# An LSTM of 192 steps: one semaphore per scan, gate o ahead of f, and one unread 512-column matmul in each step

## The edit

Three things change in the recurrent stage. The i*g product and the f sigmoid count up one semaphore, and the cell scan waits once for it; the reciprocal and the tanh likewise count up one for the output scan. The o gate goes ahead of f, on TensorE and on ScalarE. And in each step, between the recurrent matmuls and the input part, TensorE runs one more matmul, 128x128 fp16 weights against 512 fp16 columns, into bank 6, which nobody reads in this stage.

```diff
@@ semaphores
-            s_zero, s_h16, s_igps, s_fps, s_o, s_sig, s_sigf, s_sigo, s_neg, s_rec, s_ig, s_c, s_tanh, s_hq = (
+            s_zero, s_h16, s_igps, s_fps, s_o, s_sig, s_sigo, s_neg, s_igf, s_c, s_rectanh, s_hq = (
...
+            FILL = 1
@@ VectorE
-                                                     ALU.add, ALU.mult).then_inc(s_ig, 1)
-                            dve.wait_ge(s_sigf, t + 1)
-                            dve.wait_ge(s_ig, t + 1)
+                                                     ALU.add, ALU.mult).then_inc(s_igf, 1)
+                            dve.wait_ge(s_igf, 2 * t + 2)
                             dve.tensor_tensor_scan(cell[:, 1 - p, 0:2 * B], sig_f[:, :, :].rearrange("p b k -> p (b k)"),
                                                    cell[:, p, 1:2 * B + 1], 0.0, ALU.mult, ALU.add).then_inc(s_c, 1)
                             dve.wait_ge(s_neg, t + 1)
-                            dve.reciprocal(mul5[:, :, 3], o_neg[:, :]).then_inc(s_rec, 1)
-
-                            dve.wait_ge(s_rec, t + 1)
-                            dve.wait_ge(s_tanh, t + 1)
+                            dve.reciprocal(mul5[:, :, 3], o_neg[:, :]).then_inc(s_rectanh, 1)
+
+                            dve.wait_ge(s_rectanh, 2 * t + 2)
@@ ScalarE
-                            act.wait_ge(s_fps, t + 1)
-                            act.activation(sig_f[:, :, 1], f_ps[k][:, q * B:(q + 1) * B], ACT.Sigmoid,
-                                           scale=1.0 / WSC).then_inc(s_sigf, 1)
                             act.wait_ge(s_hq, t + 1)
                             act.wait_ge(s_o, t + 1)
                             act.activation(mul5[:, :, 1::3],
                                            o_ps[k][:, q * B:(q + 1) * B].unsqueeze(2).to_broadcast([P, B, 2]),
                                            ACT.Sigmoid, scale=1.0 / WSC).then_inc(s_sigo, 1)
+                            act.wait_ge(s_fps, t + 1)
+                            act.activation(sig_f[:, :, 1], f_ps[k][:, q * B:(q + 1) * B], ACT.Sigmoid,
+                                           scale=1.0 / WSC).then_inc(s_igf, 1)
...
-                                           ACT.Tanh, scale=2.0).then_inc(s_tanh, 1)
+                                           ACT.Tanh, scale=2.0).then_inc(s_rectanh, 1)
@@ TensorE
                             recur(2).then_inc(s_igps, 1)
+                            recur(3).then_inc(s_o, 1)
                             recur(1).then_inc(s_fps, 1)
-                            recur(3).then_inc(s_o, 1)
+
+                            for n in range(FILL):
+                                pe.matmul(bank[6][:, :], wh[0][:, 0:P], wh[1][:, :], start=True, stop=True)
```

More of the change, by code:

```diff
@@ L354, in build @@
             ig_ps, f_ps, o_ps = [bank[0], bank[1]], [bank[2], bank[3]], [bank[4], bank[5]]
-            s_zero, s_h16, s_igps, s_fps, s_o, s_sig, s_sigf, s_sigo, s_neg, s_rec, s_ig, s_c, s_tanh, s_hq = (
-                sem(n) for n in ("s_zero", "s_h16", "s_igps", "s_fps", "s_o", "s_sig", "s_sigf", "s_sigo", "s_neg",
-                                 "s_rec", "s_ig", "s_c", "s_tanh", "s_hq"))
+            s_zero, s_h16, s_igps, s_fps, s_o, s_sig, s_sigo, s_neg, s_igf, s_c, s_rectanh, s_hq = (
+                sem(n) for n in ("s_zero", "s_h16", "s_igps", "s_fps", "s_o", "s_sig", "s_sigo", "s_neg",
+                                 "s_ig_and_f", "s_c", "s_reciprocal_and_tanh", "s_hq"))
             ITER = T // (2 * G)
+            FILL = 1
             b2_raw = lb("b2_raw", [P, NE])
```

## The program it belongs to

```python
xg = jnp.einsum('btd,gd->btg', x, W_ih) + b_ih + b_hh      # x: (8, 192, 128)

def step(carry, xt):
    h, c = carry
    gates = xt + h @ W_hh.T
    i, f, g, o = jnp.split(gates, 4, axis=-1)
    i = jax.nn.sigmoid(i); f = jax.nn.sigmoid(f)
    g = jnp.tanh(g);       o = jax.nn.sigmoid(o)
    c = f * c + i * g
    h = o * jnp.tanh(c)
    return ((h, c), h)
```

## Baseline

| | before |
|---|---|
| time, median of 3 | 786.45 us |
| profiled execution, its own time | 787.26 us |
| its span | 785.4 us |
| mean granted TensorE clock | 0.666 |
| busy: PE / DVE / ACT | 557.4 / 474.4 / 390.8 us |
| recurrent matmuls, 128x8, x2304 | 92.7 us busy, 115.6 us idle before |
| output scan, x192 | 46.4 us busy, 25.4 us idle before |
| cell scan, x192 | 36.8 us busy, 19.7 us idle before |

### Its profile

The page is one execution under the profiler, slowest core; times in us unless marked ns, Lnnn a source line. Parts: engine busy times, 40 slices in busy tenths (PEclk is TensorE's granted clock), DMA queues, the critical chain, the costliest instruction groups (busy, mean ns, idle before and its releaser), DMA issues. The chain is left out here.

```text
span 785.4 us, 18919 instructions
## 1 busy us (share of the span) xinstructions
PE 557.4 (71%) x4711; PEld 429.3 (55%) x4712; DVE 474.4 (60%) x2391; ACT 390.8 (50%) x1620; POOL 182.3 (23%) x352
## 2 busy tenths in 40 slices
PE   4566666666666666666279889898989898860697
PEld 1255555555555555554156566666666666550596
DVE  3455555555555555554518777989898989943242
ACT  3345454554545545455344565656655565450354
POOL 3300000000000000000011544444553635435143
PEclk9655555555555555556685787868878897595699
DMA  4290000000000000000110110101010100001231
GB/s 141 74 297 0 0 0 0 0 0 0 0 0 0 0 0 0 0 0 0 52 58 8 48 34 23 54 2 55 1 55 2 55 1 1 1 1 66 70 91 47
DMA packets 14627, 24.27 MB, mean 31 GB/s; under 512 B 3392, under 2 KB 8640, under 8 KB 14448
## 3 DMA queue, kind: packets, MB, share of 16 engines
q1 hardware_dynamic: 13248, 20.96, 8.6%
q0 software_dynamic: 1184, 2.83, 1.0%
q10 hardware_dynamic: 144, 0.00, 0.0%
HBM read 18.45 MB, written 5.32 MB: 30 GB/s over the span
## 5 line engine op out<-in xcount | busy, mean ns | idle before, releaser
L494 PE MATMUL bank<-h,wh 128*128 128x8 f16 x2304 | 92.7, 171 | 115.6 <-DVE h L436 115.6
L494 PEld LDWEIGHTS bank<-h,wh 128*128 128x128 f16 x2304 | 76.3, 105 | 135.6 <-DVE h L436 135.6
L481 PE MATMUL bank<-xn_in,wi 128*128 (+1 forms) x392 | 120.3, 401 | 3.0 <-PEq L150 3.0
L450 ACT ACTIVATE sig_ig<-bank 128x16 f32<-128x16 f32 x192 | 35.5, 185 | 148.5 <-PE bank L494 148.5
L481 PEld LDWEIGHTS bank<-xn_in,wi 128*128 128x128 f32 x392 | 98.6, 311 | 4.6 <-issue 4.5
L425 DVE SCALAR_TENSOR_TENSOR cell<-sig_ig 128x8 f32<-128x8 f32 x192 | 32.4, 169 | 112.3 <-ACT sig_ig L450 112.3
L1158 DVE MATCH_REPLACE8 rest<-m,rest 128x192 f32<-128x192 f32 x288 | 95.6, 341 | 0.0
L1153 DVE MAX8 m<-rest 128x8 f32<-128x192 f32 x288 | 83.5, 344 | 0.0
L560 POOL MEMSET ones<- 8x128 f32 x1 | 0.2, 196 | 322.6 <-POOLq L368 322.6
L1210 POOL TENSOR_TENSOR prob<-keep,ex 128x192 f32<-128x192 f32 x96 | 55.6, 594 | 45.8 <-DVE keep L1170 41.4
L436 DVE TENSOR_TENSOR_SCAN h<-mul,add 128x40 f16<-128x40 f32 x192 | 46.4, 242 | 25.4
(11 more groups left out here) (228 smaller groups left out, 1091.3 us busy)
## 6 DMA issues: line engine op xcount, KB each, us to landing
ew<-expert SPq DMA_DIRECT2D x16, 258.0 KB, 2.6
xw<-expert SPq DMA_DIRECT2D x1, 4112.0 KB, 14.2
ew<-expert SPq DMA_DIRECT2D x16, 256.5 KB, 3.2
scr_x<-blank SPq DMA_DIRECT2D x1, 2441.5 KB, 20.7
xs<-scr_x SPq DMA_DIRECT2D x19, 128.5 KB, 2.1
tw<-tokw SPq DMA_DIRECT2D x1, 512.0 KB, 3.7
x_sb<-xT SPq DMA_DIRECT2D x1, 512.0 KB, 4.6
h_in<-txtT SPq DMA_DIRECT2D x1, 512.0 KB, 7.5
```

What stands on the lines that cost most here:

```text
L481: pe.matmul(o, wi[:, j * P:(j + 1) * P], xn_in[:, cols], start=(j != 2), stop=False, skip_group_check=True)
L494: mm = pe.matmul(gate_out(j, k, q * B, (q + 1) * B), wh[w][:, j * P:(j + 1) * P], h16[:, :, part], start=False, stop=False, skip_group_che ...
```

## A guess before measuring

The prediction took a four-engine dependency chain in 192 recurrent steps as the bound, not throughput. From 786.4 us, 23 saved and 3 given back made about 766; a risen clock made about 754; likeliest 756 us, range 744 to 771.

## On the chip

New time over old: 0.9741, so faster.

The changed kernel takes 766.72 us (median of 4, 763.12 to 770.36) against 787.93 us for the kernel before (median of 4). The ratio is 0.9741, 95% interval 0.9696 to 0.9787: 2.6% faster.

A forecast was written before the change was run, and what follows sets the result against it.

The forecast's parts named there:

- Merged waits, 0.12 us a step, 23 us: Recurrent stage, ahead of both scans: one semaphore instead of two removes two long hops, 0.12 us in each of 192 steps.
- The reason given: Ahead of the cell and output scans: with two waits, one seems to cost an issue slot of 0.06 us after its release.
- f behind o, perhaps 3 us lost: Cell scan: f becomes its later operand, which may give back 0.01 to 0.02 us a step, 3 us.
- the prediction's sum at an unchanged clock, 766 us: Whole kernel at the same clock: 23 us saved by merged waits, 3 us perhaps given back, about 766 us.
- The extra matmul fits into TensorE's idle time: TensorE, each recurrent step: 512 columns take 0.43 us, which just fits the 0.60 us idle less the 0.12 saved.
- The clock rises, given 60%, worth 12 us and a microsecond behind the stage: Recurrent stage: wide matmuls lift the granted clock from 0.50; the 0.36 us hop to the sigmoid loses perhaps 0.06 us.
- this case: Recurrent stage: the granted clock doesn't rise from 0.50, and the kernel takes about 766 us.
- The condition: TensorE, recurrent stage: wide full-height matmuls may lift the clock, as a less busy wide-matmul stretch ran at 1.00; 60%.
- The price: Hop from recurrent matmuls to i/g sigmoid: a risen clock takes perhaps 0.06 us off 0.36, 12 us in all.

## Looking back

### Why the prediction was right, and which of its steps failed

**The main cause.** The prediction said 756 us, 744 to 771; measured were 766.72 us, against 787.93 before. The kernel got faster because VectorE's two scans no longer lose 0.06 to 0.07 us each after their last operand. In each of the 192 steps of the LSTM, one scan computes the new cell state from the i*g product and the f sigmoid, and a second scan computes h from the reciprocal and the tanh. The product-to-scan hop fell from 0.27 to 0.21 us and the tanh-to-scan hop from 0.32 to 0.25, and the step from 1.69 to 1.57 us. The other hops moved by 0.01 us at most. With only the two waits ahead of each scan merged into one, the kernel before took 771.77 us, ratio 0.9807 (0.9762 to 0.9852). With the gate order as well and no extra matmul it took 765.38 us.

**Merged waits, 0.12 us a step, 23 us: right in size only together with the gate order.** The stage shrank by 22.4 us. With the merged waits alone it shrank by 17.8 us (323.77 to 305.93 us from first to last step). The reason given, that of two waits one costs an issue slot after its release, was only half of it: it costs when the wait written second in the source is the one that comes last. In the kernel before that was so at both scans (at the output scan in seven of eight steps). Swapping only the written order of the waits took the first hop's start-to-start time from 0.27 to 0.20 us with nothing merged. With o ahead of f, the cell scan's waits merged, and tanh and reciprocal on two semaphores in the swapped order, the kernel took 765.74 us, as fast as with one semaphore within the noise. The traces show the carrier: on VectorE, an instruction EVENT_SEMAPHORE of 21 ns ahead of each of the two scans, 192 times each in the kernel before and on the lines of the waits written second. It starts 0.04 us after the late result, and the scan 0.04 us after its end, 0.10 us in all, where a scan with one wait starts 0.03 us after its last result. In the changed kernel it is gone from both places. The Trainium skill, "Perfetto Trace Analysis", section "Identifying Dependency Chains", says that an instruction that waits on several engines may have semaphore instructions inserted ahead of it that carry the additional waits. The traces agree, with these 192 instructions of 21 ns at each scan.

**f behind o, perhaps 3 us lost: wrong in sign.** Putting f second made it the later operand of the cell scan by 0.01 us, as said, and by 0.05 us in one step of eight. But the prediction had missed what o's side chain (sigmoid, negation, reciprocal) does once the cell scan is earlier. With merged waits and f first, the reciprocal ended 0.03 us after the tanh in most steps and 0.11 us in every eighth, and held up the output scan. The step was 1.59 us and in every eighth 1.67. The gate order takes the reciprocal off the path and so is worth 6.4 us (771.77 to 765.38 us) beside the merged waits. By itself it is worth nothing: 788.72 us, ratio 0.9988 (0.9959 to 1.0017). The kernel before hid it, since there the tanh, which ended at 202.40, came 0.03 us after the reciprocal and set the start:

```profile
202.16 0.21 DVE L432 RECIPROCAL mul<-o_neg 128x8 f32<-128x8 f32 x1
```

So the prediction's sum at an unchanged clock, 766 us, lies this close to the measured 766.72 by luck in part: the merged waits alone gave some 5 us less than it took, and the gate order gave 6.4 us where it took off 3.

**The extra matmul fits into TensorE's idle time: right.** The prediction held 0.43 us of columns against 0.48 us of idle time. TensorE idled 0.60 us a step before; with the shorter step and the extra matmul it idles 0.23 us, and the hop from the output scan to the next step's matmuls stays at 0.30 us. Without the extra matmul the kernel took 765.38 us against 766.72 with it, and the stage 300.61 us against 301.40.

**The clock rises, given 60%, worth 12 us and a microsecond behind the stage: wrong, and this is the 10 us between 756 and the 766 us at the low clock.** The granted clock stayed at 0.50 through the whole stage, with TensorE busy 17.13 of 20 us. The measured time lies in the range because the range held this case too. The condition rested on a stretch of the kernel before in which TensorE was busy only 2.55 of 4 us at 1.00. But in the 4 us ahead of it TensorE was busy for all of them, and there the clock rose (0.65 on average): that stretch shows a clock that had risen already, and not what lifts it. The price was mis-sized as well. With four such matmuls in each step TensorE was busy without a gap until the clock rose, which went to 1.00 within the first 14 us of the stage. The step then took 1.54 us instead of 1.57, and the kernel 768.22 us in a single run. The hop from the recurrent matmuls to the sigmoid went from 0.37 to 0.35 us, 0.02 where the prediction had taken 0.06; over 191 steps that is 4 us at most. Three steps at the low clock, 2.54 us each, ate some 3 us of it. Behind the stage no gain shows: 429.4 us there against 428.5 in the changed kernel. The 8-column matmuls hardly feel the clock: one is recorded with 171 ns at 0.50 and 170 ns at 1.00 on average. The Trainium skill, "TensorE: Matmul & The Clock Gate", section "Single matmul latency", gives (219 + N)/1.2 ns at the low and (398 + N)/2.4 ns at the full clock for a bf16 matmul of N columns. For N = 8 that is an estimate by the Trainium skill of 189 and 169 ns, 20 ns apart, about what the hop lost. The same formula of the Trainium skill gives an estimate of 609 ns for the 512-column matmul at the low clock, where the trace has 587. The traces lie within 22 ns of these estimates, and the traces decide.

### What to carry to other kernels

In a chain of sub-microsecond hops, compare each hop with the shortest of its kind: one that is 0.06 us longer in front of an instruction with two waits can be had back by counting both producers on one semaphore, or by writing first the wait that comes last, if it is known and the other comes clearly earlier. Before pricing such a saving, look at the second operand: the one that was 0.03 us from being critical becomes it, and a reordering that is worth nothing by itself may then be worth 6 us. Don't spend work on lifting TensorE's clock where its share of the chain is a few narrow matmuls; measure first what the hop would lose.

### What the runs showed of the hardware that was not expected

- The order in which two waits of one VectorE instruction are written matters by 0.06 to 0.07 us: 0.03 or 0.04 us from the last operand to the start when the wait written first is the last to come, 0.10 or 0.11 us when the one written second is. The wait written second is carried by an instruction of its own, EVENT_SEMAPHORE, 21 ns, which the timelines leave out.
- TensorE at 86% recorded busy time (17.13 of 20 us), with one 512-column fp16 matmul in each 1.57 us step, stayed at a granted clock of 0.50 for the whole stage; it idled 0.23 us in each step. With four in each step TensorE was busy without a gap from the start of the stage until the clock rose, and the clock was at 1.00 from 50 us on to the stage's end.
- 128x8 fp16 matmuls were recorded with nearly the same mean duration at both levels of the clock, 171 and 170 ns, while four of the 512-column ones together went from 1.87 to 1.02 us.
